# A new head, merged scales, and twelve residuals added by accumulating DMAs, in a quantised FFN kernel

**Profile.** How to read it: one execution, slowest core, us unless ns; L and a number is a source line. 1 busy time by engine, 2 the same in 40 slices (tenths; PEclk the granted TensorE clock), 3 DMA queues, 4 the chain that set the end, 5 groups by cost and what they waited for, 6 DMA issues and landing times.

```text
span 94.7 us, 1583 instructions
## 1 busy us (share of the span) xinstructions
PE 57.7 (61%) x425; PEld 36.9 (39%) x430; DVE 72.2 (76%) x174; ACT 62.9 (66%) x113; POOL 67.5 (71%) x57
## 2 busy tenths in 40 slices
PE   0696596483945869568495874959566664216600
PEld 0696243262542645435364343635435432112100
DVE  4300047929889899999999999999999999994360
ACT  5000125838898998989989898898989976503100
POOL 5604079624785969999999999999999476647700
PEclk9999958999999999999999999999999999965555
DMA  1989829969641130517244260230202113022332
GB/s 21 188 305 384 226 79 238 302 119 262 259 118 54 60 111 3 164 58 220 76 157 139 82 222 10 105 115 3 111 0 111 62 52 114 0 111 87 135 118 111
DMA packets 8796, 12.05 MB, mean 127 GB/s; under 512 B 3026, under 2 KB 3922, under 8 KB 8786
## 3 DMA queue, kind: packets, MB, share of 16 engines
q1 hardware_dynamic: 7906, 10.08, 33.2%
q0 software_dynamic: 400, 1.31, 3.9%
q10 hardware_dynamic: 480, 0.54, 3.0%
HBM read 7.47 MB, written 4.46 MB: 126 GB/s over the span
## 4 chain that ended last, share of the span: by engine, by line
DVE 56%; issue 14%; DMA 10%; PE 8%; ACT 4%; POOL 2%; SPq 1%; POOLq 0%; ACTq 0%; DVEq 0%
DVE y_ps L359 13%; DVE ffn L406 12%; DVE gu L373 11%; DVE gu_ps L378 7%; DMA picked<-in_L_cond_weights,tokens 5%; DMA raw<-in_L_ffn_w_down 5%; DVE amax_m L390 4%; PE gu_ps L582 4%; PE o_ps L610 3%; ACT q_t L269 3%; DVE rscale L367 2%; POOL raw L195 2%; DVE rest L414 1%; DVE rest_sums L418 1%; DVE scale_m L395 1%
## 5 line engine op out<-in xcount | busy, mean ns | idle before, releaser
L206 POOL TENSOR_TENSOR xs<-y_bf,inv_in 128x1024 f32<-128x1024 bf16 x15 | 32.1, 2140 | 8.1 <-ACT y_bf L255 7.6
L582 PE MATMUL gu_ps<-w_t,q_t 128*128 128x256 bf16 x128 | 16.7, 274 | 17.6 <-ACT q_t L269 17.6
L262 ACT ACTIVATE q<-xs,rscale 128x512 f32<-128x512 f32 x32 | 21.4, 724 | 1.2 <-DVE rscale L367 1.1
L222 POOL TENSOR_TENSOR res<-ffn,x_sb 128x512 f32<-128x512 f32 x15 | 19.1, 1271 | 2.7 <-DVE ffn L406 2.7
L359 DVE TENSOR_REDUCE y_ps<-xs 128x2 f32<-128x1024 f32 x16 | 19.5, 1218 | 1.6 <-POOL xs L204 1.1
L582 PEld LDWEIGHTS gu_ps<-w_t,q_t 128*128 128x128 bf16 x128 | 11.2, 98 | 21.3 <-ACT q_t L269 20.2
L560 PE MATMUL y_ps<-x_sb,mix_all 128*128 128x512 f32 x32 | 17.7, 635 | 2.7 <-DMA mix_all<-in_L_cond_weights 1.9
L255 ACT ACTIVATE y_bf<-y_ps 128x512 bf16<-128x512 f32 x16 | 9.3, 580 | 11.1 <-PE y_ps L560 11.1
L269 ACT ACTIVATE q_t<-qt_ps 128x1024 bf16<-128x1024 f16 x16 | 16.2, 1014 | 0.3 <-PE qt_ps L566 0.3
L215 POOL TENSOR_TENSOR xm<-clipped,inv_mid 128x256 f32<-128x256 bf16 x16 | 11.7, 733 | 3.6 <-DVE clipped L385 3.6
L406 DVE SCALAR_TENSOR_TENSOR ffn<-o_ps,scale_m,s_out 128x512 f32<-128x512 f32 x16 | 11.9, 743 | 2.8 <-PE o_ps L610 2.8
(11 more groups left out here) (40 smaller groups left out, 56.2 us busy)
## 6 DMA issues: line engine op xcount, KB each, us to landing
x_sb<-in_x SPq DMA_DIRECT2D x16, 256.0 KB, 4.0
out<-res SPq DMA_DIRECT2D x16, 256.0 KB, 2.0
raw<-in_L_ffn_w_gate POOLq DMA_DIRECT2D x1, 512.0 KB
raw<-in_L_ffn_w_up POOLq DMA_DIRECT2D x1, 512.0 KB, 7.8
raw<-in_L_ffn_w_down SPq DMA_DIRECT2D x1, 512.0 KB, 4.7
inv_in<-in_L_ffn_inv_gate ACTq DMA_DIRECT2D x1, 256.0 KB, 4.4
inv_in<-in_L_ffn_inv_up ACTq DMA_DIRECT2D x1, 256.0 KB, 5.5
picked_dram<-picked SPq DMA_DIRECT2D x1, 256.0 KB, 3.2
```

Of the source, the lines that this page charges most:

```text
L206: nc.gpsimd.tensor_tensor(xs[t % 2][:, :, :], y_bf[t % 2][:, :].unsqueeze(1).to_broadcast([P, 2, T]), inv_in[:, :, :], ALU.mult).then_inc( ...
L222: nc.gpsimd.tensor_tensor(res[t % RES][:, :], ffn[t % 2][:, :], x_sb[:, t * T:(t + 1) * T], ALU.add).then_inc(res_done, 1)
L262: nc.scalar.activation(q[t % 2][:, m, :], xs[t % 2][:, m, :], ACT.Copy, bias=ROUND_TO_F16, scale=rscale[:, t, m:m + 1]).then_inc(q_done, 1)
L582: last = nc.tensor.matmul(gu_ps[p][:, m, :], q_t[p][:, m, c, :], w_t[j][:, m, c * I:(c + 1) * I], start=(j == 0 and c == 0), stop=(j == pa ...
```

**Old kernel.**

- Time, median of 3 runs: 98.25 us (96.46 to 98.92)
- The profiled execution: 96.62 us, its span 94.7 us
- VectorE (DVE) busy: 72.2 us, 76%
- GpSimd (POOL) busy: 67.5 us, 71%
- ScalarE (ACT) busy: 62.9 us, 66%
- TensorE (PE) busy: 57.7 us, 61%
- Chain that ended last: DVE 56%, issue 14%, DMA 10%, PE 8%, ACT 4%
- Moved by DMA: 12.05 MB

**Reference program.**

```python
x: (64, 32, 512) f32; condition: (64,); weights: (16, 32, 32)
y = einsum('bct,bcd->bdt', x, weights[condition])          # then rows of 512, bf16
def quant(v, inv):  s = max(absmax(v * inv, row) / 127, 1e-8);  return clip(round(v * inv / s)), s
qg, sg = quant(y, inv_gate);  qu, su = quant(y, inv_up)
gate = qg @ w_gate.T * sg * s_wgate;  up = qu @ w_up.T * su * s_wup       # 512 -> 256
inter = clip(silu(gate) * up, -10, 10).astype(bf16)
qi, si = quant(inter, inv_inter)
out = x + qi @ w_down.T * si * s_wdown                                     # 256 -> 512
```

**Patch.** The head: the host hands in the weights transposed, the six vectors in one row, a table of tokens and the mixing matrices as block-diagonal rows. The vectors are spread over partitions by four TensorE products with a row of ones, the block-diagonal matrices of tiles 0 to 3 are gathered by one indirect DMA each, and the first tile is quantised in halves. The products read the upper halves of the f32 weights in place. The search for low bits takes three VectorE passes between the first tiles instead of two in the tail. The two pairs of scale and reciprocal of a loop turn become one pair. For tiles 0 to 11 VectorE writes `ffn` into `sums`, and GpSimd issues a DMA of four tiles that adds them to x in SBUF; SyncE then stores four tiles at once. Tiles 12 to 15 keep the old way.

```diff
-    EARLY = 3
-    WARM_UP = 52
+    EARLY = 4
+    WARM_UP = 44
+    LAG = 3
+    GROUP = 4
+    GROUPS = 3
         # SyncE
+            def store_group(g):
+                sp.wait_ge(added[g], 16)
+                a = g * GROUP
+                sp.dma_start(out_rows[a * P:(a + GROUP) * P, :].rearrange("(t p) c -> p t c", p=P),
+                             x_sb[:, a * T:(a + GROUP) * T].rearrange("p (t c) -> p t c", c=T)).then_inc(group_stored, 16)
...
+            sp.dma_start(places[:, :], token_table).then_inc(places_in, 16)
             load(0)
             load(1)
...
+            load_weight(0, w_gate)
+            load_weight(1, w_up)
             load(2)
...
             sp.wait_ge(picked_in, 16)
             sp.dma_start(picked_dram, picked[:, :]).then_inc(picked_out, 16)
             load(3)
...
+            load_weight(2, w_down)
...
+            for t in range(11, TILES):
+                load(t)
+            for g in range(GROUPS):
+                store_group(g)
+            for t in range(GROUP * GROUPS, TILES):
                 store(t)
         # GpSimd
+            def pick_rows(t):
+                pool.indirect_dma_start(mix_all[:, t, :], None, mix_rows,
+                                        bass.IndirectOffsetOnAxis(ap=rows_of[:, t:t + 1].bitcast(mybir.dt.uint32), axis=0)
+                                        ).then_inc(early_in[t], 16)
...
+            def add_group(g):
+                pool.wait_ge(ffn_done, (g + 1) * GROUP)
+                pool.wait_ge(y_done, (g + 1) * GROUP)
+                pool.dma_start(x_sb[:, g * GROUP * T:(g + 1) * GROUP * T],
+                               sums[:, g % 2 * GROUP:(g % 2 + 1) * GROUP, :].rearrange("p t c -> p (t c)"),
+                               accum_op=ALU.add).then_inc(added[g], 16)
...
+            pick_rows(0)
+            pick_rows(1)
             pool.wait_ge(token_in, 16)
...
+            pick_rows(2)
+            pick_rows(3)
+            for i in range(TILES + 8):
+                if exists(i - 2):
+                    smooth(i - 2)
+                if exists(i - 5):
+                    smooth_mid(i - 5)
+                if i - 8 >= 0 and (i - 8) % GROUP == GROUP - 1 and i - 8 < GROUP * GROUPS:
+                    add_group((i - 8) // GROUP)
+                if GROUP * GROUPS <= i - 8 < TILES - 1:
+                    residual(i - 8)
         # VectorE
+            def scales(slot):
+                first, last = (0 if exists(slot) else 2), (3 if exists(slot - LAG) else 2)
...
+                nc.vector.tensor_scalar(scale[:, slot, first:last], amax[:, slot, first:last], 1.0 / QMAX, LEAST_SCALE,
                                         ALU.mult, ALU.max).then_inc(scale_done, 1)
...
+                nc.vector.reciprocal(rscale[:, slot, first:last], scale[:, slot, first:last]).then_inc(rscale_done, 1)
...
+                if t < GROUP * GROUPS:
+                    if t >= 2 * GROUP:
+                        dve.wait_ge(added[t // GROUP - 2], 16)
+                    nc.vector.scalar_tensor_tensor(sums[:, t % (2 * GROUP), :], o_ps[:, :], scale[:, t + LAG, 2:3],
+                                                   s_out[:, :], ALU.mult, ALU.mult).then_inc(ffn_done, 1)
+                    return
...
+            def rest_in(m):
+                dve.wait_ge(w_in[m], 16)
+                nc.vector.tensor_reduce(rest_most[:, m:m + 1], low_bits(raw[0][:, m, :]), AX.X, ALU.max).then_inc(rest_done, 1)
...
             for i in range(2, TILES + 6):
                 if exists(i - 6):
                     down_out(i - 6)
...
-                if i == TILES:
-                    rest_in_gate_up()
-                if i == TILES + 1:
-                    rest_in_down()
-                if i == TILES + 3:
+                if i in (2, 3):
+                    rest_in(i - 1)
+                if i == TILES + 4:
                     raise_flag()
         # TensorE
+            spread_row(0, 0, T)
+            spread_row(1, T, 2 * T)
             mix_in_batch(0)
             mix_in_batch(1)
-            weight(0)
-            mix_in_batch(2)
-            weight(1)
-            transpose_q(0)
-            weight(2)
-            for i in range(3, TILES + 6):
+            spread_row(2, 2 * T, 2 * T + 2 * I)
+            spread_row(3, 2 * T + 3 * I, 3 * T + 3 * I)
+            for i in range(2, TILES + 6):
+                if exists(i):
+                    mix_in_batch(i)
                 if exists(i - 3):
                     gate_up(i - 3)
-                if exists(i):
-                    mix_in_batch(i)
+                if exists(i - 6):
+                    down(i - 6)
                 if exists(i - 2):
                     transpose_q(i - 2)
-                if exists(i - 6):
-                    down(i - 6)
                 if exists(i - 5):
                     transpose_mid(i - 5)
```

More of the change, by code:

```diff
@@ L57, in adaln_ffn @@
         raw = [sb(f"raw{j}", [P, 3, 1024], F32) for j in range(PARTS)]
-        w_t = [sb(f"w_t{j}", [P, 3, 1024], BF16) for j in range(PARTS)]
         ones = sb("ones", [P, 1], F32)
-        rest = sb("rest", [P, 1024], F32)
-        rest_sums = sb("rest_sums", [P, 2], F32)
+        rest_most = sb("rest_most", [P, 3], F32)
         flag = sb("flag", [1, 1], F32)
@@ L265, in q_out @@
             def q_out(t):
-                act.wait_ge(qt_done, t + 1)
+                if t == 0:
+                    for m in range(2):
+                        act.wait_ge(qt_done, m + 1)
+                        nc.scalar.activation(q_t[0][:, m, :, :], qt_ps[m][:, m, :, :], ACT.Copy,
+                                             bias=-float(OFFSET)).then_inc(qt_out, 1)
+                    return
+                act.wait_ge(qt_done, t + 2)
                 if t >= 2:
@@ L316, in again @@
                 act.wait_ge(again_stored, t * 16 + 16)
+            act.dma_start(vector_row[:, :], vectors).then_inc(vectors_in, 16)
+            act.dma_start(tokens[:, :], token.unsqueeze(1)).then_inc(token_in, 16)
             act.preload_act_table(ACT.Silu)
[L319 to L325, removed]
+            act.wait_ge(spread_done, 1)
+            nc.scalar.activation(inv_in[:, 0, :], spread[0], ACT.Copy).then_inc(inv_gate_out, 1)
             for i in range(TILES + 6):
@@ L334, in _ @@
                     gate_silu(i - 3)
-                if exists(i):
-                    y_out(i)
                 if exists(i - 2):
                     q_out(i - 2)
+                if i == 1:
+                    act.wait_ge(spread_done, 4)
+                    nc.scalar.activation(s_out[:, :], spread[3], ACT.Copy).then_inc(s_out_out, 1)
             act.wait_ge(flag_done, 1)
             with act.If(act.value_load(flag[0:1, 0:1].bitcast(I32)) != 0):
-                for n in range(3 * (PARTS - 1)):
-                    left_weight_out(n)
                 for p in range(RES):
-                    act.wait_ge(stored[p], 16 * (TILES // RES))
+                    act.wait_ge(stored[p], 16)
+                act.wait_ge(group_stored, 16 * GROUPS)
+                for t in range(GROUP * GROUPS):
+                    act.dma_start(x_sb[:, t * T:(t + 1) * T], x_rows[t * P:(t + 1) * P, :]).then_inc(again_x, 16)
                 with act.Fori(0, TILES) as turn:
@@ L520, in keep_warm, with spread_row @@
             def keep_warm(products):
-                pe.wait_ge(ident_done, 1)
                 for _ in range(products):
-                    nc.tensor.matmul(qmt_ps[:, 0, IC:2 * IC, :].rearrange("p c r -> p (c r)").bitcast(F32),
-                                     ident_bf16[:, :], ident_bf16[:, :], start=True, stop=True)
-            def transpose_weight(j, m):
-                blocks, chunks = (IC, TC) if m < 2 else (TC, IC)
-                for b in range(blocks):
-                    for c in range(chunks):
-                        src = raw[j][:, m, (b * chunks + c) * P:(b * chunks + c + 1) * P]
-                        dst = wt_ps[m][:, (c * blocks + b) * P:(c * blocks + b + 1) * P]
-                        last = nc.tensor.transpose(dst, bf16_top(src), ident_bf16[:, :])
-                return last
-            def weight(m):
-                pe.wait_ge(w_in[m], 16)
-                transpose_weight(0, m).then_inc(wt_done, 1)
-            def left_weight(n):
-                pe.wait_ge(left_done, n + 1)
-                if n >= 3:
-                    pe.wait_ge(left_t_out, n - 2)
-                transpose_weight(1 + n // 3, n % 3).then_inc(left_t_done, 1)
+                    nc.tensor.matmul(qt_ps[0][:, 0, 0:2, :].rearrange("p c r -> p (c r)").bitcast(F32),
+                                     warm[:, :], warm[:, :], start=True, stop=True)
+            def spread_row(n, first, last):
+                nc.tensor.matmul(spread[n], one_row[:, :], vector_row[:, first:last],
+                                 start=True, stop=True).then_inc(spread_done, 1)
             def add_rests():
-                pe.wait_ge(ones_done, 1)
-                pe.wait_ge(rest_done, 2)
```

(91 more changed lines are left out.)

268 lines of the change are left out of this document (124 added, 144 removed).

**Predicted.** Limits: transfers and a serial chain in the head, nearly full VectorE, GpSimd and ScalarE in the loop, VectorE's chain in the tail. 5 + 2.5 + 2.4 - 1 = 9 us, from 98.25 to 89.0 us, range 85.5 to 93.5.

**After the run.** The edit cost 2.7% of the run time.

The kernel became slower: the ratio of the times is 1.027, 95% interval 1.018 to 1.036. The medians of all ten runs are 102.32 us after and 98.5 us before; the ratio compares only executions near the fastest of their kernel, so that six of the ten runs after, of 101.8 to 104.7 us, are left out and four of 99.2 to 99.8 us count. The profiled execution took 100.39 us, its span is 98.5 us.

What follows compares the result with a forecast made beforehand.

Steps and rivals of the forecast that it cites:

- a head shorter by 5 us: Head: one gather per tile replaces serial small blocks, weight transposes and most broadcasts go; first gate-up near 15 us; 5 us taken.
- a loop shorter by 2.5: Loop: GpSimd loses 1.27 us on twelve tiles; pace falls from 4.07 to about 3.85 us a tile, 2.5 us gained.
- a tail shorter by 2.4: Tail: the two low-bit searches of 1.22 and 1.21 us leave VectorE's chain, 2.4 us gained.
- 1 us charged for the low-bit passes moved into the first tiles: First tiles: three low-bit passes now stand between them, where VectorE partly waits for others; a cost of 1 us.
- the wait for the last stores: End: third accumulating DMA's store, with stores of tiles 12 to 15 queued behind, can outlast computing; 0 to 4 us.
- the 8 us of the prediction: Head: the first mixing product was estimated to start near 8 us, against 10.30 us before.
- the predicted limit: Loop: ScalarE loses no work; its 9.45 us of 10 busy at the old pace make 3.85 us a tile.
- harmless in the loop: Loop: the accumulating DMAs of the first two groups lie far from any wait.
- The risk named for the other side: Tile 8 and end: accumulating 1 MB takes over 15 us, writes and last stores wait; about 99 us; slower 0.02, within 2% 0.04.

**Why the prediction was wrong.**

A gain of 9 us was forecast, to 89 us; a loss of 2.7% was measured. The likeliest case was the sum of a head shorter by 5 us, a loop shorter by 2.5, a tail shorter by 2.4 and 1 us charged for the low-bit passes moved into the first tiles. The two large gains failed to come, and the wait for the last stores, which was named as "0 to 4 us" but counted as nothing in the sum, came nearly in full. Between the forecast (8.9 us less) and the profile (a span of 3.8 us more) lie 12.7 us: about 6.8 are the head, 3.1 the end, 2.5 the loop and 0.3 the tail with the passes.

**The main cause of the loss is the third accumulating DMA at the end.** It can be issued only when tile 11 is done (82.44 us), it landed 7.1 us later, and SyncE, which works in order, issued the 1 MB store at 89.58 us and the stores of tiles 12 to 15 behind it, from 90.00 to 94.32. The span ended 7.04 us after the start of the last VectorE addition, against 3.97 us before the change: 3.07 us of the 3.8 us by which the span grew. With that one DMA left out (its four tiles stored as x alone) the distance was 4.36 us, the loop's length the same to 0.01 us, the span 95.4 us, and its two shortest runs, 97.3 and 97.6 us, lay among those of the kernel before. With only two groups of four added by DMA the distance was 3.8 us, though the times were still 1.015 (1.008 to 1.023) of those before. The prediction saw this wait and gave a size that held (3.07 us lies in its 0 to 4), but counted nothing for it in the likeliest case, with the issue some 10 us before the end. The computing did end 9.7 us after the issue (92.15), so that number was right; the transfer of 7.1 us, the 1 MB store of 4.3 us (its median from issue to landing) and the stores in line behind it need more than that.

**The head: a gain of 5 us was predicted, the first gate-up output came 1.8 us later instead (22.62 against 20.82 us).** This is the term of the sum that was most in error. The estimate counted what the change removes from the head (small block transfers, weight transposes) and not what it adds to TensorE: four f32 products that spread the vectors. In the kernel after the chain lies on TensorE without a break from 1.06 to 16.49 us, and the spread products (lines of tile `gu_ps`, `o_ps` and `qmt_ps`) stand for 3.71 + 1.21 + 0.86 = 5.78 us of it (start, length, engine, tile, line):

```profile
5.93 3.71 PE gu_ps L551 x4
9.64 3.71 PE y_ps L568 x4
13.36 1.21 PE o_ps L551 x2
14.56 0.86 PE qmt_ps L551 x2
15.42 1.07 PE y_ps L568 x2
```

Not all of it is a loss. The first mixing product came 0.7 us earlier than before all the same (9.57 against 10.30 us, where 8 was predicted), and in four other profiles of kernels with these products the first four passes took 1.98 us instead of 3.78; in three of those TensorE then stood 1.8 to 3.4 us waiting for the gathered mixing matrix. What was lost lies between the first mixing product and the first gate-up product: 11.02 us against 9.37. In this stretch stand the last two spread products. The program's order then puts the first tile's quantisation on ScalarE behind the copy of the third mixing product; with that order turned round alone, the first gate-up product came at 18.91 instead of 20.59 us, some 0.6 us of which came from an earlier third mixing product in that profile. And TensorE, busy until 16.48 us, stood idle until 17.86 for the first quantised tile; its granted clock read 1.00 until 17 us and then 0.51 from 17 to 24, that is the 1.2 GHz level, with the first gate-up product 1.92 us long against 1.04 before, when the clock of the same stretch read 1.00. Bringing the mixing matrices early did not help by itself: with the weights issued behind the gathers the first mixing product began at 7.09 us, earlier than the 8 us of the prediction, and the first gate-up product still at 20.77; but there the granted clock read 0.50 from 8 to 20 us, so that run doesn't show what the matrices cost at the full clock. How the 1.8 us divide among the spread products, the order, the matrices and the clock no run settled: in the profiles of five kernels with one and the same head the first gate-up product started anywhere between 20.59 and 23.42 us.

**The loop: a pace of 3.85 us was predicted, limited by ScalarE; a tile took 3.95 us, with two turns of about 4.7 and the low-bit passes in the first ones, and from the first to the last gate-up output nothing was gained (59.98 against 60.02 us).** ScalarE did not set the pace in the changed kernel: from 50 to 60 us VectorE was busy 9.93 us and ScalarE 9.10. The merged scale of three columns, which reads and writes SBUF, waits on VectorE for GpSimd's running smoothing to end: 0.40 us in most turns, 1.17 and 1.06 us where GpSimd had first to issue an accumulating DMA. Before the change the two-column scale read PSUM (`y_ps`) and took 0.15 us, and the one-column scale, SBUF to SBUF, 0.14 us, also inside GpSimd's smoothing (at 50.46 and 50.73 us in one of 50.19 to 52.33). Groups of the kernel before (line, operation, count, busy us, mean ns, idle before):

```profile
L364 DVE TENSOR_SCALAR scale<-y_ps 128x2 f32<-128x2 f32 x16 | 2.4, 150 | 0.1
...
L395 DVE TENSOR_SCALAR scale_m<-amax_m 128x1 f32<-128x1 f32 x16 | 2.2, 137 | 0.1
```

With the merged instruction split into three of one column (0.27 us together) the pace was 3.82 us, and ten tiles took 2.5 us less (38.23 against 40.72 us; the times were 1.013, 1.004 to 1.022, of those before): the predicted gain was there, with ScalarE then busy 9.88 us of 10, and this wait took it. So the predicted limit was about right, and the step that failed is that the merged pair was taken as shorter work for VectorE and not as a wait. The Trainium skill, "SBUF — State Buffer", section "Who interferes with whom", says that a `tensor_scalar` in a two-port mode and a GpSimd instruction exclude each other from a shared pair of ports for the whole of an instruction. The trace agrees: start plus length, the scale of 48.70 + 0.40 us ends with the smoothing of 46.93 + 2.15, and that of 52.66 + 1.17 with that of 51.27 + 2.52. That a two-port mode of the three-column form is the reason would fit this rule; the runs show the waiting and its absence, not the mode, nor why the one-column form and the one that reads PSUM escape it.

**The tail: 2.4 us were predicted from the two low-bit passes leaving VectorE's chain.** One of them lay ahead of the last gate-up output and one behind it; behind it 1.03 us were gained (9.89 to 8.86 us), and in the turn before it 0.44 us (3.96 to 3.52), 1.5 us together. After the passes the tail still runs through TensorE and VectorE in turn, one down product of 1.01 us and one output of 0.75 us per tile. The 1 us charged for the passes in the first tiles was too much: the first four turns took 15.74 us against 15.39, 0.35 us more, and one of them holds a scale that waited 0.80 us for GpSimd.

**The accumulating DMAs were taken as harmless in the loop, and there they were better than that.** With all residuals back on GpSimd and the merged scale kept, the pace was 4.70 us a tile: the residual of 1.28 us pushes the smoothing back, and the scale waits 1.14 us for it in nearly every tile. Moving the adds off GpSimd thus mostly paid for the new wait of the scale, and the last of the three groups lost more at the end than was left over.

**The risk named for the other side** was an accumulation of over 15 us per MB that holds up tile 8 as well. It took 7.1 to 8.2 us; no output of VectorE waited for it, and only the third one came too late, at the end.

**What to carry to other kernels.**

Work that is taken off an engine and put into large batched transfers can be paid at the end of the kernel, as here, where the last batch lies in full behind the last piece that it contains, together with every store queued behind it in the same program; size the last batch by that. When small VectorE instructions are merged or their operands moved from PSUM to SBUF, look in the trace whether the new form ends with a GpSimd instruction: one instruction of three columns can cost more than three of one. In a head, add up what the new form puts on each engine, not only what it takes away.

**What the runs showed of the hardware.**

- An accumulating DMA of 1 MB, SBUF to SBUF, took 7.1 to 8.2 us from issue to landing and 0.88 to 0.99 us of GpSimd to issue; a plain store of 1 MB took 4.3 us (medians and ranges of the kernel after).
- A scale of 128x3 elements on VectorE took from 0.16 to 1.17 us, by where it fell in GpSimd's instruction; one of 128x1 0.15 us.
- Gathers of 64 KB landed up to 6.1 us after their issue with 1 MB of weights on their way, and the second one 2.5 us after its issue with the weights held back.
- In the head TensorE's granted clock read 1.00 while the first four spread passes of 512 columns took 3.78 us; in the kernel with the quantisation put first, whose row read 1.00 there too, the same four took 2.22 us. The row alone doesn't tell the pace of a short stretch.
